# A group's gathered row maxima in PSUM instead of SBUF, in a one-core attention block

## What was changed

The gathered maxima no longer have a tile of their own in SBUF. They are written to columns 256 to 271 of the PSUM bank whose first 256 columns later take the transposes of the same group. That bank is now taken by "peaks" on VectorE, under a kind of its own (psH, at most two), and no longer by "shift" on TensorE (it was one of the three of psM). In the order's estimates, "peaks" has 720 ns instead of 900, and ScalarE's row scaling ("norm") 1000 instead of 820; "invert" now names "out" of the group before as a need. One memset at the start is gone.

```diff
-    MOST = {"psX": 2, "psW": 2, "psM": 3, "psS": 4, "psO": 2, "psU": 2}
+    MOST = {"psX": 2, "psW": 2, "psM": 3, "psS": 4, "psO": 2, "psU": 2, "psH": 2}
...
-        self.add(self.normer(k, u), rank, 750 if self.normer(k, u) == "dve" else 820, ("norm", k, u, r), [("gp", "rstd", k, u, r)])
+        self.add(self.normer(k, u), rank, 750 if self.normer(k, u) == "dve" else 1000, ("norm", k, u, r), [("gp", "rstd", k, u, r)])
...
-            add("dve", s - 0.2, 900, ("peaks", u, g), [("dve", "peak", u, g, r, a, ci) for r, a, ci, _ in jobs],
-                [("MHL", ("pe", "shift", u, g))])
-            add("pe", s - 0.2, 300, ("shift", u, g), [("dve", "peaks", u, g)], [("psM", ("act", "shift", u, g))])
+            add("dve", s - 0.2, 720, ("peaks", u, g), [("dve", "peak", u, g, r, a, ci) for r, a, ci, _ in jobs],
+                [("MHL", ("pe", "shift", u, g)), ("psH", ("act", "shift", u, g))])
+            add("pe", s - 0.2, 300, ("shift", u, g), [("dve", "peaks", u, g)])
...
-            add("dve", s + 0.95, 1600, ("invert", u, g), [("pe", "sum", u, g, last)])
+            add("dve", s + 0.95, 1600, ("invert", u, g), [("pe", "sum", u, g, last)]
+                + [("dve", "out", *divmod(s - 1, 4))] * (s > 0))
...
-        MX = sb("MX", [128, 2, 4, 4], F32)
...
-                    e.activation(MROW[:, :], bank(*s)[0:8, 0:256].bitcast(F16), ACT.Copy).then_inc(a_m, 1)
+                    e.activation(MROW[:, :], bank("peaks", u, g)[0:8, 0:256].bitcast(F16), ACT.Copy).then_inc(a_m, 1)
...
-                    e.memset(MX[:, :, :, :], 0.0).then_inc(v_c, 1)
...
-                    e.tensor_reduce(MX[:, i, :, :].rearrange("p r a -> p (r a)"),
+                    mx = bank(*s)[:, 256:272].rearrange("p (r a) -> p r a", a=4)
+                    if order.emptier[s]:
+                        dv.wait_ge(*emptied(*order.emptier[s]))
+                    e.tensor_reduce(bank(*s)[:, 256:272],
                                     maxima(u, g).rearrange("p r a c -> p (r a) c"), AX.X, ALU.max).then_inc(v_m, 1)
                     dv.wait_ge(v_m, at + 1)
                     if n > 1:
                         dv.wait_ge(p_m, PE["shift", *divmod(n - 2, 4)])
-                    e.tensor_scalar(MHL[:, i, :, 0, :], MX[:, i, :, :], -1.0 / SM, None, ALU.mult, ALU.bypass).then_inc(v_m, 1)
+                    e.tensor_scalar(MHL[:, i, :, 0, :], mx, -1.0 / SM, None, ALU.mult, ALU.bypass).then_inc(v_m, 1)
                     dv.wait_ge(v_m, at + 2)
-                    e.scalar_tensor_tensor(out=MHL[:, i, :, 1, :], in0=MX[:, i, :, :], scalar=-1.0 / SM,
+                    e.scalar_tensor_tensor(out=MHL[:, i, :, 1, :], in0=mx, scalar=-1.0 / SM,
                                            in1=MHL[:, i, :, 0, :], op0=ALU.mult, op1=ALU.subtract).then_inc(v_m, 1)
...
-                    half = bank(*s)[0:8, 0:256].bitcast(F16)
+                    half = bank("peaks", u, g)[0:8, 0:256].bitcast(F16)
```

More of the change, by code:

```diff
@@ L579, in sandwich_block @@
                (slice(7, 8), None, slice(7, 8)))
-        READY, IDH_AT, FOLDED = 8, 9, 19
+        READY, IDH_AT, FOLDED = 7, 8, 19
         BIAS = 9 * 16
@@ L601, in sandwich_block @@
         DV = counted(order.dve, lambda s: {
-            "choose": ("p", 4 if s[-1] else 2), "consts": ("c", 8), "ident": ("c", 1), "wmax": ("p", 1), "bmax": ("p", 3),
+            "choose": ("p", 4 if s[-1] else 2), "consts": ("c", 7), "ident": ("c", 1), "wmax": ("p", 1), "bmax": ("p", 3),
             "allmax": ("p", 2), "scales": ("p", (16, 12, 6)[s[-1]] if s[0] == "scales" else 0), "wlow": ("w", 4 if s[0] == "wlow" and s[1] < 2 else 1),
```

## What the kernel has to compute

```python
x = x + _layernorm(_L0_attn_ref(_layernorm(x), Wq, bq, Wk, bk, Wv, bv, Wp, bp))
x = x + _layernorm(_L0_ffn_ref(_layernorm(x), W, b, logits, u))      # one of 8 experts: x @ W[idx] + b[idx]

# in _L0_attn_ref
att = jnp.einsum('bhtd,bhsd->bhts', q, k) * (1.0 / math.sqrt(D))
att = jnp.where(mask[None, None, :, :] == 0, -jnp.inf, att)
att = jax.nn.softmax(att, axis=-1)
y = jnp.einsum('bhts,bhsd->bhtd', att, v)
```

## Baseline

| what | value |
|---|---|
| median of three runs | 2431.74 us |
| the profiled execution's own time | 2432.43 us |
| its span | 2430.6 us |
| TensorE matmul busy | 2284.5 us (94%) |
| VectorE busy | 1725.1 us (71%) |
| ScalarE busy | 1748.0 us (72%) |
| GpSimd busy | 1558.4 us (64%) |
| TensorE busy, 80 to 2360 us of the span | 500.99 + 578.17 + 569.54 + 541.25 = 2189.95 us |
| chain of work that ended last: TensorE, VectorE, ScalarE | 68%, 13%, 8% |
| share of that chain on line L1055 (the high half of MHL) | 3% |

### One profiled run, no edit

One profiled execution on the slowest core, in us unless ns is written; L12 is line 12 of the kernel. 1 busy time (PEld: TensorE's weight loads), 2 busy tenths in 40 slices (PEclk: granted clock), 3 DMA queues, 4 the chain that ended last, 5 costly groups with the idle time before them and its releaser, 6 DMA issues.

```text
span 2430.6 us, 43417 instructions
## 1 busy us (share of the span) xinstructions
PE 2284.5 (94%) x14996; PEld 959.5 (39%) x14996; DVE 1725.1 (71%) x4774; ACT 1748.0 (72%) x3206; POOL 1558.4 (64%) x1440
## 2 busy tenths in 40 slices
PE   4899999999999998998999998999799999999897
PEld 2444433433444443433344443343244444333332
DVE  7777787675568777778267768778827677677774
ACT  7568677678767777677866867767677686776683
POOL 3247567788647567588943758668865565776644
PEclk9899999999999999999999999999999999999998
DMA  7213121121233212112141312102113221301001
GB/s 197 72 42 84 33 60 52 28 69 46 56 83 72 59 48 62 30 43 51 37 100 50 85 43 62 57 23 56 40 35 98 75 60 41 85 23 32 17 14 44
DMA packets 224358, 137.49 MB, mean 57 GB/s; under 512 B 146730, under 2 KB 196618, under 8 KB 224138
## 3 DMA queue, kind: packets, MB, share of 16 engines
q1 hardware_dynamic: 222310, 134.65, 21.8%
q10 hardware_dynamic: 1828, 0.07, 0.0%
HBM read 39.69 MB, written 16.78 MB: 23 GB/s over the span
## 4 chain that ended last, share of the span: by engine, by line
PE 68%; DVE 13%; ACT 8%; issue 6%; POOL 4%; DMA 1%; SPq 0%; POOLq 0%; ACTq 0%; DVEq 0%
PE acc L1310 12%; PE acc L1274 11%; PE acc L1294 10%; PE acc L1245 9%; PE acc L1246 8%; PE acc L1247 8%; PE acc L1325 7%; ACT P L962 5%; DVE MHL L1055 3%; DVE MP L1044 3%; DVE acc L1040 3%; POOL P L824 2%; PE acc L1298 2%; DVE STA L1021 1%; PE acc L1250 1%
## 5 line engine op out<-in xcount | busy, mean ns | idle before, releaser
L962 ACT ACTIVATE P<-acc,EX 128x512 f32<-128x512 f32 (+2 forms) x1920 | 1078.1, 640 | 297.7 <-PE acc L1298 138.4
L824 POOL TENSOR_TENSOR P<-P 128x512 f32<-128x512 f32 x732 | 908.6, 1276 | 102.0 <-PE acc L1310 72.4
L1044 DVE TENSOR_REDUCE MP<-acc 128x1 f32<-128x512 f32 (+1 forms) x1088 | 719.5, 679 | 212.2 <-PE acc L1274 208.8
L1040 DVE CUSTOM_DVE_ANT_0 acc<-acc,CB 128x96 f32<-128x96 f32 (+7 forms) x1024 | 449.9, 456 | 253.0 <-PE acc L1274 249.4
L1274 PE MATMUL acc<-KST,QST 96*128 96x512 f16 (+10 forms) x2112 | 592.7, 336 | 38.8 <-DVE MP L1040 21.5
L1294 PE MATMUL acc<-QST,KST 98*128 98x512 f16 (+2 forms) x1920 | 587.1, 357 | 32.4 <-DVE MP L1040 15.4
L1310 PE MATMUL acc<-P,V 128*32 128x512 f32 (+2 forms) x3840 | 435.5, 548 | 1.3 <-ACT P L962 1.1
L1274 PEld LDWEIGHTS acc<-KST,QST 96*128 96x128 f16 x2112 | 194.7, 98 | 352.1 <-issue 60.3
L1294 PEld LDWEIGHTS acc<-QST,KST 98*128 98x128 f16 x1920 | 183.5, 98 | 292.3 <-ACT P L962 55.8
L815 POOL TENSOR_TENSOR QKL<-SC,QKH 128x384 f16<-128x384 f32 (+1 forms) x128 | 136.3, 1065 | 211.8 <-ACT QKH L937 211.5
L803 POOL TENSOR_TENSOR RR<-RR,NHALF 128x1 f32<-128x1 f32 x256 | 144.0, 566 | 183.7 <-DVE NM L1026 183.3
(11 more groups left out here) (152 smaller groups left out, 3010.2 us busy)
## 6 DMA issues: line engine op xcount, KB each, us to landing
QST<-QKH SPq DMA_DIRECT2D x128, 128.0 KB, 3.2
XR<-in_L_attn_x_dram SPq DMA_DIRECT2D x60, 256.0 KB, 2.8
out_dram<-XR SPq DMA_DIRECT2D x60, 256.0 KB, 2.1
KST<-QKH SPq DMA_DIRECT2D x128, 96.0 KB, 2.6
XB<-in_L_attn_x_dram SPq DMA_DIRECT2D x48, 252.0 KB
QST<-QKL SPq DMA_DIRECT2D x64, 128.0 KB, 3.3
KST<-QKL SPq DMA_DIRECT2D x64, 96.0 KB, 2.7
XB<-in_L_attn_x_dram SPq DMA_DIRECT2D x20, 256.0 KB, 3.4
```

The lines of the kernel that those rows point to most:

```text
L824: e.tensor_tensor(P[:, acc, a, :], P[:, acc, a, :], P[:, buf, a, :], ALU.add).then_inc(g_s, 1)
L962: e.activation(P[:, p_buf[u, g, sb_], a, t0:512], bank(*step)[:, t0:512], ACT.Exp, scale=EX[:, 1:2]).then_inc(a_e, 1)
L1040: e.tensor_tensor_reduce(out=ps, in0=ps, in1=MASKM[:, 512 - n:512], scale=1.0, scalar=-3.0e38, op0=ALU.add, op1=ALU.max, accum_out=maxima( ...
L1044: e.tensor_reduce(maxima(u, g)[:, r, a, ci:ci + 1], bank(*s)[:, 0:n], AX.X, ALU.max).then_inc(v_m, 1)
```

## Timing with the edit

Faster: a run takes 3.4% less time than it did.

The changed kernel takes 2348.27 us (median of 4 runs, 2347.16 to 2349.85), the kernel before beside it 2431.86 us. The ratio is 0.9656, with a 95% interval of 0.964 to 0.9673: 83.6 us less. The forecast was 58 us less, 2374 us; the measured time is just inside the low end of its range (2348).

A forecast was written before the change was run, and what follows sets the result against it. TensorE was taken to bound the kernel's middle. From 2431.7 us, 50 us of waits and some 8 us of slow matmuls, 58 us together, were subtracted to give 2374 us, range 2348 to 2402 us.

The forecast's parts named there:

- The high half's instruction lasts as long as GpSimd works, and with a PSUM input it falls to 174 ns: VectorE's tensor_scalar making MHL's high half: its 64 executions would take 11.1 us instead of 96.6 us, freeing 85 us of VectorE.
- One instruction is behind the waits: The tensor_scalar making MHL's high half, 174 ns at best but up to 9592 ns, was said to cause many TensorE waits.
- TensorE's idle time falls by 50 us: Of 59.3 us in TensorE's four largest waits on VectorE reductions that free a bank, 50 us were counted as gain.
- The four waits counted on: TensorE's four largest waits ending on VectorE reductions that free a bank: 21.5, 15.4, 12.1 and 10.3 us, 59.3 us together.
- Some 8 us for matmuls that run slowly behind a stall: On TensorE, matmuls that ran slowly after a stall, such as one of 0.61 us, were to give some 8 us.
- The busy term: The forecast's gain of some 8 us from TensorE matmuls that ran slowly after a stall.
- the idle term: The forecast's gain of 50 us from TensorE's four largest waits, 59.3 us together.
- The bank taken earlier and the new order: some 10 us either way: Taking the PSUM bank earlier and the new instruction order might cost or give some 10 us; not in the sum.
- The way to a slower end: the instruction still waits with its input in PSUM: High half still waits for GpSimd while a group holds one of eight banks: about 2445 us; slower overall given 0.05.

## Looking back

### Why the prediction had the cause and undersized the gain

The main cause is settled: two VectorE instructions of 16 elements, which split a group's maxima into a high and a low half, waited for GpSimd while they read the maxima in SBUF, and VectorE's delay stopped TensorE, which bounds the kernel. That GpSimd is what they waited for stands in the trace of the kernel before: all 55 of their executions that took over 230 ns ended 28 to 36 ns after the end of a GpSimd instruction. With the maxima put back in SBUF and all else of the change kept, the kernel took 2433.79 us, as before. With the maxima in SBUF and the order of before, but both instructions in a form with one input and an accumulator, which doesn't wait (low half left out), it took 2356.18 us instead of 2432.89, 76.7 us less. The change as a whole gave 83.6 us.

Point by point:

- *The high half's instruction lasts as long as GpSimd works, and with a PSUM input it falls to 174 ns.* Right: 96.6 us in 64 executions became 11.2 us, at most 176 ns each. The Trainium skill, "VectorE: DVE Perf Modes", section "Why PSUM operands drop a tier", says that a PSUM operand rules out the mode that uses both SBUF read ports. The trace agrees as far as the wait goes: with the PSUM input it is gone.
- *One instruction is behind the waits.* Incomplete: there were two. The low half's instruction reads two operands in SBUF. In the kernel before it took 31.6 us instead of the 11.1 us that it needs, and with the high half alone made free of the wait it took 110.5 us and the kernel 2435.12 us, as slow as ever. The Trainium skill, "SBUF — State Buffer", section "Who interferes with whom", says that a VectorE instruction with two SBUF inputs contends with a GpSimd instruction that reads SBUF, while `tensor_scalar` with an accumulator output is outside the contending modes. This case agrees with both: 110.5 us for the one, 169 to 171 ns for the other. That the forecast held in spite of this is luck: the change happens to move an input of both. The pair gave back 105.9 us of VectorE (128.2 to 22.3) where the forecast counted 85.
- *TensorE's idle time falls by 50 us.* Nearly right: it fell by 56.6 us (146.1 to 89.5). The four waits counted on went from 59.3 to 14.9 us and gave 44.4 us of it; the rest came from TensorE's other waits.
- *Some 8 us for matmuls that run slowly behind a stall.* This is the term that was mis-sized. TensorE's busy time fell by 28.6 us for the same matmuls. The forecast looked at one slow matmul where it had to look at the granted clock. Between 100 and 2300 us of the kernel before, TensorE's eight longest standstills took 2.9 to 8.9 us, and with each of them a stretch of 3.4 to 10.2 us at half clock began during the standstill or within 1 us of its end. Over the whole span TensorE was busy at half clock for 71.9 us before and 32.2 us after, which is worth some 18 to 20 us by what equal matmuls took at either clock (an estimate). The other 9 to 11 us are not the clock's: with the maxima back in SBUF and the new order kept, the busy time was already 7.3 us shorter at nearly the same clock, so most of them seem to come with the new order, and the rest stays open. The busy term, 20.6 us too small, and the idle term, 6.6 us too small, make up the difference between 58 us and the 85 us of the profiled spans.
- *The bank taken earlier and the new order: some 10 us either way.* The size was right. With the wait absent in both, the new order took 2347.08 us and that of before 2356.18 us. With the wait present there was no difference (2433.79 against 2434.33 us).
- *The way to a slower end: the instruction still waits with its input in PSUM.* It didn't happen; the largest execution is 176 ns.

The estimate of the row scaling, which the forecast gave no term of its own, is no part of the gain: put back to 820 ns, the changed kernel took 2345.42 us. Raised alone in the kernel before, it cost 44 us (2478.41 us), in an order where the two instructions took 174.8 instead of 128.2 us.

### What to carry to other kernels

When a tiny VectorE instruction has a median near its minimum and a maximum of microseconds, set it beside GpSimd's timeline, and look at every instruction behind it that has the same kind of operands: freeing one alone handed the wait to the next and gained nothing. Where TensorE bounds the kernel, price a stall as its idle time and the busy time at half clock that goes with it; here that added about a third (some 18 to 20 us to 56.6 us). Judge a change of the order with such waits removed: here they swung by 46 us with the order, while with the waits gone the new order was worth 9 us.

### What the runs showed of the hardware

A wait for GpSimd can last through several of its instructions. In the kernel before, the wait of 6.57 us at 925.09 us began within the first of these lines and went on across the next instruction and the four additions that end at 931.61 us:

```profile
918.19 7.43 POOL L824 TENSOR_TENSOR P<-P 128x512 f32<-128x512 f32 x6
...
925.59 1.15 POOL L810 TENSOR_TENSOR XP<-XB,XP 128x512 f16<-128x512 f32 x1
```

A GpSimd addition takes 1276 ns on average, and the longest wait was 9592 ns. But VectorE also got in between two GpSimd instructions that followed each other without idle time. Here the high half ended 0.04 us after the first addition, with the second already started, and the low half then waited for that second one:

```profile
229.82 1.28 POOL L824 TENSOR_TENSOR P<-P 128x512 f32<-128x512 f32 x1
...
229.82 2.51 POOL L824 TENSOR_TENSOR P<-P 128x512 f32<-128x512 f32 x2
...
230.09 1.05 DVE L1055 TENSOR_SCALAR MHL<-MX 128x16 f16<-128x16 f32 x1
...
231.17 1.19 DVE L1057 SCALAR_TENSOR_TENSOR MHL<-MX,MHL 128x16 f16<-128x16 f32 x1
```

Of the 55 executions over 230 ns, 40 ended so, with the next GpSimd instruction already started. The cost of a wait was thus anything from the rest of one GpSimd instruction to eight of them. What in the chip decides between the two engines, these runs don't show.

No execution of the pair in the kernel before got by in its 174 ns or so inside a GpSimd instruction of 128x384 or 128x512 elements; in the changed kernel 67 of the 128 did.

In the trace of the kernel before, the 1-element `tensor_scalar` instructions of the layer norm, with operands in SBUF as well, never took over 156 ns in 512 executions, and through 278 of them a GpSimd instruction was running; why they are spared while 16 elements are not was not tried.
